# Graph attention on eight cores: own features stored contiguously, the score matrix on another DMA queue, and another order of the first tiles

### What does this kernel compute?

```python
def reference(x, adj, W, attn):                 # x 8192x256, adj 8192x8192 int32
    h0 = maximum(layernorm(x), 0)
    h = h0 @ W                                  # W 256x256
    s1, s2 = h @ attn[:256, 0], h @ attn[256:, 0]
    e = leaky_relu(s1[:, None] + s2[None, :], 0.2)
    e = where(adj > 0, e, -9e15)
    return x + elu(softmax(e, axis=1) @ h)
```

### Which lines change?

The own features get a DRAM tensor of their own, in contiguous pairs of tiles. The score matrix is issued by ScalarE ahead of everything that it does, instead of fifth by SyncE. W is issued in mid kernel, ahead of adjacency pair 12, instead of ahead of pair 1, and adjacency pair 0 goes ahead of the features of group 1. The own dots for `s1` read `wa` from PSUM, so that only the second `wa` is copied. ScalarE measures no tile of group 1 ahead of its first group: three tiles more (five in all) are measured in steps 0 to 2 of that group, and masks 0 and 1 are made before `exps(0)`. The exponentials of own tiles 4 to 7 and the high part of value 3 come in step 0, ahead of mask 4. The numbers of dummy matmuls that fill TensorE's early time are changed.

```diff
-WARM_FIRST, WARM_SECOND, WARM_THIRD = 12, 14, 8
+W_PAIR, W_HIGH_IN, W_REST_IN = 12, 4, 5
+WARM_FIRST, WARM_SECOND, WARM_THIRD = 15, 22, 6
...
+    x_own_dram = nc.dram_tensor("x_own_pairs", [GROUP // 2, PART, 2, F], FP32, kind="ExternalInput").ap()
...
-        ACT_MEASURED_IN = (((), (3,), (4,), (), (), (), (), ()),) \
+        ACT_MEASURED_IN = (((0, 1), (2, 3), (4,), (), (), (), (), ()),) \
             + (((0,), (1,), (2,), (3,), (), (), (), ()),) * (GROUPS - 1)
...
             for i in range(GROUP // 2):
-                sync.dma_start(x_own[:, 2 * i:2 * i + 2, :], x_dram[0][:, 2 * i:2 * i + 2, :]).then_inc(x_first[i], 16)
-            sync.dma_start(score_sb[:, :], score_dram).then_inc(attn_loaded, 16)
+                sync.dma_start(x_own[:, 2 * i:2 * i + 2, :], x_own_dram[i]).then_inc(x_first[i], 16)
+            load_adj(0)
             load_x(1)
-            load_adj(0)
-            sync.dma_start(w_sb[:, :, :], w_dram).then_inc(w_loaded, 16)
+            load_adj(1)
             per_group = GROUP // PAIR
-            for m in range(1, PAIRS):
+            for m in range(2, PAIRS):
+                if m == W_PAIR:
+                    sync.dma_start(w_sb[:, :, :], w_dram).then_inc(w_loaded, 16)
...
+            def keep_wa():
+                act.wait_ge(wa_done, 2)
+                nc.scalar.activation(wa_bc[:, :], ps_wa[1], ACT.Copy).then_inc(wa_ready, 1)
...
+            act.dma_start(score_sb[:, :], score_dram).then_inc(attn_loaded, 16)
             for k in range(BY_ACT[0]):
                 mean_by_act(0, k)
             for k in range(BY_ACT[0]):
                 squares_by_act(0, k)
             for k in range(GROUP):
                 centre(0, k)
-                if k == 5:
-                    keep_wa(0)
-            keep_wa(1)
-            measured_before = BY_ACT[1] - sum(len(tiles) for tiles in ACT_MEASURED_IN[0])
-            for k in range(measured_before):
-                mean_by_act(1, k)
-            for k in range(measured_before):
-                squares_by_act(1, k)
+            keep_wa()
+            make_mask(0)
             act.wait_ge(const_ready, 6)
             act.wait_ge(s1_ready, 1)
             nc.scalar.activation(r_own[:, :], s1_own[:, :], ACT.Exp, bias=ln_weight[:, 0:1], scale=SLOPE - 1.0) \
                 .then_inc(r_exp_ready, 1)
-            make_mask(0)
+            make_mask(1)
             exps(0)
             keep_r(0)
             value_high(0, 0)
             keep_r(1)
             value_high(0, 1)
-            make_mask(1)
...
                 for k in range(GROUP):
                     j = g * GROUP + k
-                    if g == 0 and k == SCORED_AT:
-                        exps(1)
...
                     for i in HIGHS_IN[k]:
-                        if g > 0 or k > 0:
+                        if g > 0 or k > 1:
                             value_high(g, i)
...
+                    if g == 0 and k == 0:
+                        exps(1)
+                        value_high(0, 3)
                     if j + MASK_LEAD < TILES:
                         make_mask(j + MASK_LEAD)
...
             def dot_s1(k):
                 if k == 0:
-                    dve.wait_ge(wa_ready, 1)
-                dot(0, k, 0, raw_s1, s1_dotted, k)
+                    dve.wait_ge(wa_done, 1)
+                dot(0, k, ps_wa[0], raw_s1, s1_dotted, k)
...
-            dve.wait_ge(wa_ready, 2)
+            dve.wait_ge(wa_ready, 1)
```

More of the change, by code:

```diff
@@ L70 @@
 W_LAG = 2
-W_HIGH_IN, W_REST_IN = 4, 5
+W_PAIR, W_HIGH_IN, W_REST_IN = 12, 4, 5
 BY_ACT = (2, 5) + (4,) * (GROUPS - 2)
@@ L83, in build_program @@
 def build_program(nc):
-    x_dram = nc.dram_tensor("x_nodes", [GROUPS, PART, GROUP, F], FP32, kind="ExternalInput").ap()
+    x_own_dram = nc.dram_tensor("x_own_pairs", [GROUP // 2, PART, 2, F], FP32, kind="ExternalInput").ap()
+    x_dram = nc.dram_tensor("x_nodes", [GROUPS - 1, PART, GROUP, F], FP32, kind="ExternalInput").ap()
     adj_dram = nc.dram_tensor("adj_columns", [PAIRS, PART, PAIR, ROWS], I32, kind="ExternalInput").ap()
@@ L112, in build_program @@
         attn_col = score_sb[:, KC * F:].rearrange("p (c a) -> p c a", c=KC)
-        wa_bc = sb("wa_bc", [PART, 2, F], FP32)
+        wa_bc = sb("wa_bc", [PART, F], FP32)
         x_own = sb("x_own", [PART, GROUP, F], FP32)
@@ L352, in load_x @@
                     sync.wait_ge(centred_ready, (n - X_RING + 1) * GROUP)
-                sync.dma_start(x_ring[:, (n - 1) % X_RING, :, :], x_dram[n]).then_inc(x_loaded[(n - 1) % X_RING], 16)
+                sync.dma_start(x_ring[:, (n - 1) % X_RING, :, :], x_dram[n - 1]).then_inc(x_loaded[(n - 1) % X_RING], 16)
             def load_adj(m):
@@ L381, in general @@
             def general():
-                for n in range(GROUPS):
-                    sync.dma_start(g_feat[:, group_of(n), :], x_dram[n]).then_inc(g_x_loaded, 16)
+                for i in range(GROUP // 2):
+                    sync.dma_start(g_feat[:, 2 * i:2 * i + 2, :], x_own_dram[i]).then_inc(g_x_loaded, 16)
+                for n in range(1, GROUPS):
+                    sync.dma_start(g_feat[:, group_of(n), :], x_dram[n - 1]).then_inc(g_x_loaded, 16)
                 sync.wait_ge(g_s2T_ready, 1)
@@ L475, in value_high @@
                                      scale=value_scale[:, j:j + 1]).then_inc(high_ready, 1)
-            def keep_wa(a):
-                act.wait_ge(wa_done, a + 1)
-                nc.scalar.activation(wa_bc[:, a, :], ps_wa[a], ACT.Copy).then_inc(wa_ready, 1)
+            def keep_wa():
+                act.wait_ge(wa_done, 2)
+                nc.scalar.activation(wa_bc[:, :], ps_wa[1], ACT.Copy).then_inc(wa_ready, 1)
             def keep_r(half):
@@ L587, in general @@
             def general():
-                act.wait_ge(g_x_loaded, 16 * GROUPS)
+                act.wait_ge(g_x_loaded, 16 * (GROUPS - 1 + GROUP // 2))
                 act.wait_ge(g_shift_ready, 1)
@@ L648, in norm_step, with dot @@
                 op.then_inc(chain_step, 1)
-            def dot(n, k, a, raw, dotted, place):
+            def dot(n, k, wa, raw, dotted, place):
                 j = n * GROUP + k
@@ L654, in dot @@
                 nc.vector.scalar_tensor_tensor(out=dot_out[:, place, :], in0=centred[:, n % 2, k, :], scalar=1.0,
-                                               in1=wa_bc[:, a, :], op0=ALU.mult, op1=ALU.mult,
+                                               in1=wa, op0=ALU.mult, op1=ALU.mult,
                                                accum_out=raw[:, j:j + 1]).then_inc(dotted, 1)
@@ L662, in dot_s2 @@
                     dve.wait_ge(s2_dotted, (n - 1) * GROUP + k + 1)
-                dot(n, k, 1, raw_s2, s2_dotted, k)
+                dot(n, k, wa_bc[:, :], raw_s2, s2_dotted, k)
             def finish_s2(p):
@@ L1122 @@
         in_maps.append({
-            "x_nodes": np.ascontiguousarray(x[nodes].reshape(GROUPS, GROUP, PART, F).transpose(0, 2, 1, 3)),
+            "x_own_pairs": np.ascontiguousarray(x[own].reshape(GROUP // 2, 2, PART, F).transpose(0, 2, 1, 3)),
+            "x_nodes": np.ascontiguousarray(x[nodes[ROWS:]].reshape(GROUPS - 1, GROUP, PART, F).transpose(0, 2, 1, 3)),
             "adj_columns": np.ascontiguousarray(adj_own.T.reshape(PAIRS, PAIR, PART, ROWS).transpose(0, 2, 1, 3)),
```

### Where does the old version spend its time?

One profiled execution on the slowest core, in us unless ns is written; L12 is line 12 of the kernel. 1 busy time (PEld: TensorE's weight loads), 2 busy tenths in 40 slices (PEclk: granted clock), 3 DMA queues, 4 the chain that ended last, 5 costly groups with the idle time before them and its releaser, 6 DMA issues.

```text
span 203.0 us, 4632 instructions; the slowest of 8 cores (201.7 to 203.0 us)
## 1 busy us (share of the span) xinstructions
PE 193.3 (95%) x1686; PEld 170.2 (84%) x1686; DVE 164.2 (81%) x479; ACT 159.9 (79%) x373; POOL 15.2 (8%) x18
## 2 busy tenths in 40 slices
PE   8199999999999999999999999999999999999991
PEld 8189888888888888888888888888888888888871
DVE  0647999999999999999999999998997666015564
ACT  2859999999999999999999999799979000026652
POOL 1020003002100300020030003000300000000000
PEclk9859999999999999999999999999999999999999
DMA  5999999999999999999998999866600000000112
GB/s 138 324 333 349 283 308 329 336 331 344 345 292 299 302 295 250 312 295 291 289 300 291 279 292 316 252 221 207 210 0 0 5 0 0 3 0 26 55 52 78
DMA packets 7653, 43.80 MB, mean 216 GB/s; under 512 B 848, under 2 KB 1872, under 8 KB 2640
## 3 DMA queue, kind: packets, MB, share of 16 engines
q1 hardware_dynamic: 7632, 43.52, 68.7%
HBM read 42.47 MB, written 1.05 MB: 214 GB/s over the span
## 4 chain that ended last, share of the span: by engine, by line
PE 90%; DMA 4%; ACT 2%; DVE 1%; SPq 1%; issue 0%; DVEq 0%
PE acc L990 28%; PE acc L987 28%; PE acc L988 28%; DMA score_sb<-w_columns_attn 4%; PE acc L959 2%; PE acc L1015 1%; PE acc L951 1%; SPq L362 1%; ACT act_out L443 1%; DVE out_rows_sb L839 1%; ACT act_out L437 1%; PE acc L1027 1%; PE acc L1031 1%; PE acc L1024 1%; PE acc L969 1%
## 5 line engine op out<-in xcount | busy, mean ns | idle before, releaser
L990 PE MATMUL acc<-arena 128*128 128x257 f16 x512 | 139.5, 275 | 0.0
L988 PE MATMUL acc<-arena 128*128 128x257 f16 x512 | 139.0, 272 | 0.0
L987 PE MATMUL acc<-arena 128*128 128x257 f16 x512 | 138.7, 272 | 0.0
L714 DVE SCALAR_TENSOR_TENSOR arena<-r_bc,u_word,arena 128x1024 f32<-128x1024 f32 (+1 forms) x65 | 82.1, 1264 | 7.6 <-PE acc L990 7.4
L425 ACT ACTIVATE arena<-arena 128x1024 bf16<-128x1024 int32 x64 | 66.5, 1042 | 0.0
L988 PEld LDWEIGHTS acc<-arena 128*128 128x128 f16 x512 | 49.6, 97 | 7.6
L987 PEld LDWEIGHTS acc<-arena 128*128 128x128 f16 x512 | 50.4, 99 | 6.3
L990 PEld LDWEIGHTS acc<-arena 128*128 128x128 f16 x512 | 49.7, 97 | 6.5
L474 ACT ACTIVATE arena<-arena,value_scale 128x256 f16<-128x256 f32 x64 | 30.2, 495 | 0.1
L654 DVE SCALAR_TENSOR_TENSOR dot_out<-arena,wa_bc 128x256 bf16<-128x256 f32 x72 | 27.0, 416 | 3.3 <-ACT wa_bc L479 2.8
L702 DVE SCALAR_TENSOR_TENSOR arena<-arena,value_scale 128x256 f16<-128x256 f32 x64 | 29.7, 474 | 0.0
(11 more groups left out here) (70 smaller groups left out, 98.2 us busy)
## 6 DMA issues: line engine op xcount, KB each, us to landing
arena<-adj_columns SPq DMA_DIRECT2D x32, 1024.0 KB, 7.3
arena<-x_nodes SPq DMA_DIRECT2D x7, 1024.0 KB, 10.0
x_own<-x_nodes SPq DMA_DIRECT2D x4, 256.0 KB, 5.0
out_rows<-out_rows_sb SPq DMA_DIRECT2D x8, 128.0 KB, 2.0
score_sb<-w_columns_attn SPq DMA_DIRECT2D x1, 258.0 KB, 7.5
w_sb<-w_rows SPq DMA_DIRECT2D x1, 256.0 KB, 12.4
```

The lines of the kernel that those rows point to most:

```text
L714: nc.vector.scalar_tensor_tensor(out=word[:, j % WORD_RING, rows], in0=r_bc[:, rows], scalar=u_word[:, j:j + 1], in1=mask[:, j % MASK_RING ...
L987: nc.tensor.matmul(sums, high, value_high, start=(j == 0), stop=False)
L988: last = nc.tensor.matmul(sums, rest, value_high, start=False, stop=False)
L990: last = nc.tensor.matmul(sums, high, value_rest, start=False, stop=(j == TILES - 1))
```

### How fast was the old version?

| what | value |
|---|---|
| median of 3 runs | 204.69 us (204.53 to 204.82) |
| the profiled execution: its own time / span of its slowest core | 204.8 us / 203.0 us |
| busy, share of the span: TensorE, VectorE, ScalarE | 95%, 81%, 79% |
| chain that ended last: TensorE, DMA, ScalarE | 90%, 4%, 2% |
| waits of TensorE that the trace names | 4.2 us for `score_sb`, 1.0 us for `ones`, both before the first tile |
| ScalarE: one mask / one value's high part | 1042 ns / 495 ns |
| ScalarE, measuring one tile: its mean / its squares | 402 ns / 494 ns |
| VectorE: one word / one dot / one value's rest part | 1264 ns / 416 ns / 474 ns |
| granted TensorE clock (1.00 is full speed) by stretch: 0 to 6, 6 to 10.2, 10.2 to 14, 14 to 20.7, 20.7 to 190 us | 1.00, 0.83, 0.50, 0.88, 1.00 |
| DMA share and rate, 6 to 20.7 us | 0.99 to 1.04, 321 to 351 GB/s |

### Faster or slower?

Change in run time: -0.32%.

The changed kernel took 204.11 us (median of 6 runs, 203.86 to 204.43), the kernel before 204.76 us beside it: a ratio of 0.9968, 95% interval 0.9956 to 0.998. That is 0.65 us faster, where 1.9 were forecast.

The account below looks back on a forecast made before the run. TensorE was taken as the bound: the end is the start of its products plus a fixed length. Starting 3.3 us sooner, less 1.4 given back at tile 7, nets 1.9 us: 202.8 us, range 201.4 to 204.1.

Parts of the forecast that it names:

- The score matrix no longer holds the start: Before the first product: dots wait for the own features instead, start at 10.0 to 10.7 us, saving 2 to 2.8 us.
- products begin near 17.5 us, 3.3 sooner: Start of products: the first product, 3.82 us behind the own exponential, comes near 17.5 us, saving 3.3 us.
- The matrix shares the DMA engines with the own features: Early loads: DMA sharing, together with the dots' PSUM reads, may cost 0.5 us.
- The end is the start plus a fixed length: After 20.77 us TensorE runs 64 tiles of 24 matmuls without a gap, unless a tile comes late.
- given back at tile 7: 3.3 - 1.4: First group: tile 7 comes about 1.4 us late, leaving 1.9 us net of the 3.3 saved.
- 0.2 us to spare: First group: tile 7 had 0.2 us of slack before it would come late.
- ScalarE is 1.6 us later against the first word: First group: three measurements (3 x 0.89) fall behind the first word and one mask (1.04) leaves, making ScalarE 1.6 us later.

### Why was the prediction wrong?

The main cause: the time is set by when ScalarE is through its work on the first group, not by when TensorE begins. The mark for it is ScalarE's exponential of group 1, the first instruction that needs all the scores of that group; VectorE makes the word of tile 7 as soon as these scores are there, and TensorE, once it has that word, never waits again. TensorE's last product follows this exponential by 157.5 to 157.6 us on every core of the kernel before, on every core of the changed one, and on 55 of 56 cores of all changed kernels that were run. The change brought the first product 2.79 us sooner (mean over the cores, 20.22 to 17.43), but that exponential only 0.38 sooner (37.59 to 37.21), and the last product 0.48 sooner (195.21 to 194.72). Two runs show it as a cause. With three of ScalarE's measurements left out of the first group the first product came 0.23 us later than in the change, and yet the exponential and the last product both came 1.06 us sooner, and the time fell to 0.9911 of the kernel before. With only the contiguous own features and the score matrix's new queue added to the kernel before, the first product came 1.37 us later than in the whole change, the exponential 0.10 later, and the time was the same, 0.9967.

Point by point:

- *The score matrix no longer holds the start; products begin near 17.5 us, 3.3 sooner.* Right on the slowest core: 17.48 us, 3.29 sooner. The score product ran in 1.89 us at full clock, the first dot followed the last statistics, and dots on PSUM cost no more than those on SBUF (0.41 to 0.42 us each against 0.42 to 0.43). But the slowest core before was the one whose products began last of all eight (20.77 us, the others 19.51 to 20.64), and as a mean the start came only 2.79 us sooner.
- *The matrix shares the DMA engines with the own features, which may cost half a microsecond.* This passed over a part that the early start needs. The contiguous layout had no term in the sum. With the features 8 KB apart and all else of the change kept, their last statistics ended 2.4 us later, and the kernel took 1.0071 of the time before. With the layout as before and the matrix moved alone it took 1.0058, and ScalarE could begin on the own features at 6.66 to 9.21 us, where it was 4.91 to 7.42 before. The Trainium skill says in *DMA: Bandwidth & Descriptors*, section *Issuing engines are not separate DMA queues*, that DMAs issued by different engines run on the same 16 DMA engines and interleave; the trace agrees: the matrix issued by ScalarE delayed features issued by SyncE, by 1.9 us as a mean of these starts.
- *The end is the start plus a fixed length, less what is given back at tile 7: 3.3 - 1.4.* The form of the sum holds, and tile 7 was the right tile. Its word was said to have 0.2 us to spare; it had 0.1 (the last product stood 157.62 us behind the exponential before, 157.52 after, means over the cores). The kernel before was thus already in balance, and a start that comes sooner was worth little more than what it took off ScalarE's own time up to that exponential.
- *ScalarE is 1.6 us later against the first word.* This is the step that failed. The sign was right, the size too small: from the first product to the exponential of group 1 it is 17.37 us before and 19.78 after, 2.4 more. Of these, 1.8 are work (ScalarE is busy for 19.18 us of that stretch, 17.36 before), where three measurements in and one mask out had given 1.6. The other 0.6 are waits, which the sum put at nothing: 0.59 us idle against 0.01, all of it for adjacency that was not there so early. Ahead of the first product ScalarE waited for it too, so that in all it is 0.2 to 2.2 us on each core, 0.85 as a mean, none before. From the first product to the last, TensorE took 2.30 us longer, where 1.4 was allowed. As means, 2.79 - 2.30 gives the 0.48 us; of the 1.4 us that are missing from the forecast 1.9, 0.9 are this return and 0.5 the start.

What hid it in the trace of the kernel before: the last product follows the first one at a fixed distance there too, 174.96 to 175.05 us on all cores, so TensorE looks like the only bound. In the changed kernel that distance is 176.1 to 178.1 us, while the one from the exponential stays.

How the expected gain went is read from ScalarE's waits up to that exponential, means over the cores. Those for the product `wa` fell from 1.12 us to nothing, and those for own features and their means from 4.52 to 3.72. In their place came 0.85 for adjacency, 0.44 until its first work (it issues a DMA first) and 0.49 more for scores. Its work was 30.58 and is 30.44 us, its idle time 7.01 and 6.77. So its idle time hardly changed, and with it the end.

What takes the early start back differs between the kernels. In the changed one it is mostly the order of ScalarE's work: with the score matrix back on SyncE's queue (205.5 us) five cores began as late as before, had no wait for adjacency at all, and ScalarE was still 1.8 us later against the first product, and TensorE stalled 1.1 us. With only the contiguous features and the matrix's new queue added to the kernel before (204.36 us), where no work was moved, it is mostly adjacency: ScalarE was 1.14 us later against the first product, and 0.94 of that were waits for it. One attempt to bring adjacency sooner gained nothing clear of noise: with pair 1 loaded ahead of the features of group 1 the ratio was 0.9951 against 0.9968, intervals that overlap, for ScalarE waited for other pairs instead.

What stays open: what the early start would be worth if adjacency were never late, since no run took these waits away. How the 0.65 us splits between the cores is open too: the time is that of the slowest core, which was core 0 in the profile before and core 5 after, and only one execution of each has a trace. That the other parts of the change (PSUM dots, load order, order of masks) are worth nothing together follows, within the intervals of some 0.3 us either way, from the two equal ratios; each by itself was not tried.

### What carries over to other kernels?

When TensorE never waits, look for the engine that is busy for the whole stretch and find the one of its instructions that the end follows at a fixed distance, over all cores. One kernel's trace can show two such distances, as here; only a run that takes work off the engine and moves the end tells which counts. A slack of 0.1 us between two engines means two bounds, and a change that relieves one alone gains no more than that slack. Work that fills a wait is not free to move: price an earlier start on the busiest engine's own sum of work and waits, and ask for each of its inputs whether it will be there that much sooner. A DMA that is issued sooner can hold up those beside it, as the score matrix did the own features here, so the order and layout of both belong in the sum.

### What was not expected of the hardware?

Own features of 256 KB a pair, issued first by SyncE: with the score matrix on ScalarE's queue, ScalarE could begin on the first pair at 3.92 to 5.94 us where a pair is contiguous, and at 6.09 to 8.53 us where its 128 pieces of 2 KB stand 8 KB apart; with the matrix behind them on SyncE's queue, at 3.55 to 4.03 us against 4.91 to 7.42 (that last kernel differs in the order of later loads too).

Core 1 of the changed kernel shows what a gap on TensorE cost. Windows of it: length, busy PE, PEld, DVE, ACT, POOL, clock, DMA share, GB/s:

```profile
8.10:13.10 5.00, 5.00 (x45) 4.87 (x43) 4.88 (x29) 3.57 (x8) 1.65 (x1) 1.00 1.02 326
13.10:15.20 2.10, 0.06 (x1) 0.00 (x0) 2.06 (x15) 1.58 (x3) 0.00 (x0) 1.00 0.96 308
15.20:19.10 3.90, 3.84 (x20) 3.87 (x21) 3.60 (x17) 2.76 (x7) 0.00 (x0) 0.56 1.00 334
```

TensorE's dummy matmuls ran out 2.10 us before the spread of the own exponential over the partitions on this core, whose last own statistics ended latest of the eight, at 10.05 us. The granted clock then was 0.56 of 2.4 GHz, near the lower level of 1.2, the spread took 1.94 us instead of 1.06, and the first product came at 19.14 us where the other cores had 16.71 to 17.84. Core 5, idle for 1.46 us at that place, kept the full clock. The end hardly noticed: the last product of core 1 came at 195.28 us, inside the 194.13 to 195.59 of the other cores.
